# A batch's setup spread over the chunks of the batch before it

**Profiler page.** How to read it: one execution, slowest core, us unless ns; L and a number is a source line. 1 busy time by engine, 2 the same in 40 slices (tenths; PEclk the granted TensorE clock), 3 DMA queues, 4 the chain that set the end, 5 groups by cost and what they waited for, 6 DMA issues and landing times.

```text
span 1123.4 us, 23208 instructions
## 1 busy us (share of the span) xinstructions
PE 947.6 (84%) x10044; PEld 512.1 (46%) x10044; DVE 706.2 (63%) x1115; ACT 509.9 (45%) x831; POOL 247.4 (22%) x349
## 2 busy tenths in 40 slices
PE   3568898999787887998778979989999967887998
PEld 1346442345563422345545323456666645532345
DVE  7878634885685348875966378842323396636984
ACT  1034564564335555552345645533333323563553
POOL 6514000000550000003750004603545220001220
PEclk9588998999888989999789989999999999997999
DMA  8000000001200001013030003334666310001342
GB/s 339 6 1 2 2 1 1 38 39 57 87 2 2 2 1 38 39 57 106 2 95 2 1 1 120 143 121 144 216 206 200 139 42 3 3 1 38 116 138 80
DMA packets 27919, 73.89 MB, mean 66 GB/s; under 512 B 5285, under 2 KB 6569, under 8 KB 27690
## 3 DMA queue, kind: packets, MB, share of 16 engines
q1 hardware_dynamic: 19754, 48.29, 11.8%
q0 software_dynamic: 8064, 24.13, 6.8%
HBM read 36.22 MB, written 36.18 MB: 64 GB/s over the span
## 4 chain that ended last, share of the span: by engine, by line
PE 52%; DVE 20%; issue 5%; ACT 4%; DMA 1%; POOL 0%; SPq 0%; DVEq 0%; ACTq 0%
PE ps L1800 7%; PE ps L1633 7%; DVE arena L1168 5%; DVE m3part L1091 4%; PE ps L1903 4%; PE ps L1919 4%; PE ps L1620 3%; PE ps L1780 3%; PE ps L1784 3%; PE ps L1593 2%; PE ps L1731 2%; ACT prob L800 2%; PE ps L1586 2%; PE ps L1763 2%; DVE r_all L1192 2%
## 5 line engine op out<-in xcount | busy, mean ns | idle before, releaser
L1168 DVE TENSOR_REDUCE arena<-ps 128x16 bf16<-128x1024 f32 x132 | 161.0, 1220 | 88.5 <-PE ps L1731 78.4
L1091 DVE TENSOR_REDUCE m3part<-ps 128x2 f32<-128x1024 f32 x128 | 154.3, 1221 | 59.3 <-PE ps L1586 59.2
L842 ACT ACTIVATE prob<-ps 128x512 f32<-128x512 f32 (+1 forms) x288 | 147.8, 560 | 60.5 <-PE ps L1763 54.7
L800 ACT ACTIVATE prob<-ps 128x1024 f32<-128x1024 f32 x128 | 126.6, 1023 | 74.8 <-PE ps L1593 74.6
L1633 PE MATMUL ps<-arena 64*64 64x64 f32 x3840 | 136.7, 228 | 6.5 <-DVE arena L1135 3.1
L1633 PEld LDWEIGHTS ps<-arena 64*64 64x64 f32 x3840 | 125.9, 142 | 29.5 <-issue 12.7
L809 ACT ACTIVATE arena<-ps 128x512 f32<-128x512 f32 x96 | 56.9, 596 | 90.0 <-PE ps L1633 89.0
L464 POOL TENSOR_TENSOR arena<-xb,sb_const 128x512 f32<-128x512 f32 x7 | 7.7, 1097 | 390.9 <-DMA xb<-x 390.7
L902 ACT ACTIVATE prob<-ps 128x512 f32<-128x512 f32 x96 | 52.0, 595 | 81.2 <-PE ps L1903 81.2
L1586 PE MATMUL ps<-coef_t,g 64*128 64x512 bf16 x256 | 52.1, 425 | 41.0 <-DVE m3part L1091 34.9
L855 ACT ACTIVATE out_sb<-ps 128x512 f32<-128x512 f32 x64 | 38.2, 597 | 95.2 <-PE ps L1800 95.2
(11 more groups left out here) (293 smaller groups left out, 1427.9 us busy)
## 6 DMA issues: line engine op xcount, KB each, us to landing
out<-out_sb SPq DMA_DIRECT2D x32, 512.0 KB, 2.7
rows_dram<-o_even SPq DMA_DIRECT2D x12, 512.0 KB, 8.2
y_dram<-prob SPq DMA_DIRECT2D x12, 512.0 KB, 3.3
arena<-out SPq DMA_DIRECT2D x6, 512.0 KB, 5.3
ql_bd<-rows_dram SPq DMA_DIRECT2D x6, 512.0 KB, 5.4
kl_bd<-rows_dram SPq DMA_DIRECT2D x6, 512.0 KB, 5.5
arena<-out SPq DMA_DIRECT2D x8, 256.0 KB, 2.9
out<-arena SPq DMA_DIRECT2D x8, 256.0 KB, 2.0
```

Of the source, the lines that this page charges most:

```text
L800: act.activation(p3[:, a:a + 2, :].rearrange("p n (e c) -> p e n c", e=2), ps[:, bank:bank + 2, :].rearrange("p e (n c) -> p e n c", n=2), ...
L842: act.activation(p1[:, g, pp, 0:w], ps[:, 2 + pp % 2, 0:w], ACT.Exp).then_inc(S["p1_ready"], 1)
L1091: ins = dve.tensor_reduce(m3part[:, p:p + 2, u % CH], ps[:, bank:bank + 2, :], AX.X, ALU.max)
L1168: dve.tensor_reduce(halves[:, :, MAXROW:MAXROW + 8], ps[:, 0:2, :].rearrange("p a (h c) -> p a h c", c=LM), AX.X, ALU.max).then_inc(S["s1m ...
```

**Old kernel.**

| | us |
|---|---|
| median of 3 runs (lowest, highest) | 1118.07 (1117.2, 1119.72) |
| the profiled execution | 1126.27 |
| span in its trace | 1123.4 |
| TensorE matmul busy | 947.6 (84%) |
| VectorE busy | 706.2 (63%) |
| ScalarE busy | 509.9 (45%) |
| GpSimd busy | 247.4 (22%) |

**Reference program.**

```python
h = tok(x, kernel, bias)              # 16-step product of cos + i sin per point, then 2 -> 256
h = concatenate([h, txt], axis=1)     # (4, 4096 + 128, 256)
h = h + attn(layernorm(h))            # landmark attention: 16 heads, 64 landmarks
h = h + ffn(layernorm(h))             # 8 experts, top 2, low rank; on 2048 rows
...
def attn(hidden_states):
    q, k, v = split(hidden_states @ Wqkv + bqkv)          # q scaled by 16 ** -0.5
    q_l, k_l = mean of each 66 neighbouring tokens of q, k  # 64 landmarks
    attn1 = softmax(q @ k_l.T); attn2 = softmax(q_l @ k_l.T); attn3 = softmax(q_l @ k.T)
    out = attn1 @ (pinv(attn2) @ (attn3 @ v))             # pinv: 6 iterations
    return out @ Wout + bout
```

**Change tried.** Text rows and landmark sums of the next batch are made in the second chunk; its coefficients are turned in the ninth chunk and the drain; masks and query table in the drain for the second and third batch, and at the start of the fourth. The first batch keeps its setup at the start. The query table lies in bank 0 and the landmark scores in bank 1. ScalarE's sines of the next batch stand ahead of the copy of the turned matrix (`xt`); the points of the batch after next are loaded ahead of the stores; `klt` is a new tile. The core of the diff:

```diff
 # ScalarE
             def setup_sequence(b, last):
+                if first(b):
+                    for i in range(0, C9, 2):
+                        coefficient_rows(b, i)
+                    text_values(b)
                 for i, (g, bank) in enumerate(G_ORDER):
...
+                if not last:
+                    sines(b + 1)
                 act.wait_ge(S["xt_ps"], b + 1)
                 act.activation(xt, pinv_bank(0), ACT.Copy).then_inc(S["xt_sb"], 1)
...
             def batch(b, last):
-                setup_sequence(b)
-                if not last:
-                    sines(b + 1)
+                setup_sequence(b, last)
                 landmarks(b, last)
...
                 chunk(b, CH, 0, P, True, True, CH // 2 - 1)
+                u_copy(b, CH, 1, 0, P)
                 out_copy(b, CH - 1, 1, 0, CH // 2 - 1)
-                u_copy(b, CH, 1, 0, P)
+                if not last:
+                    coefficient_rows(b + 1, CH)
                 out_copy(b, CH - 1, 1, 1, CH // 2 - 1)
 # VectorE
                 if not last:
-                    own[0, 1] = [lambda: text_rows(b + 1)]
-                    own[1, 1] = [coefficients]
-                    own[CH - 1, 1] = [landmark_coefficient_parts]
-                    own[CH, 1] = own.get((CH, 1), []) + [lambda: residual_coefficient_parts(True)]
+                    own[0, 1] = [lambda: coefficients(b + 1), lambda: text_rows(b + 1)]
+                    own[1, 0] = [lambda: text_turned(b + 1), lambda: landmark_sums(b + 1)]
+                    own[1, 2] = [lambda: text_bias(b + 1)]
+                    own[1, 1] = [lambda: landmark_projections(b + 1)]
+                    own[CH - 1, 0] = [landmark_coefficient_parts]
+                    own[CH - 1, 1] = [lambda: residual_coefficient_parts(True)]
...
                 if b == NB - 2:
                     turned_rows(0)
+                elif not last:
+                    masked(b + 1, ql_bd, qlt, "qlbd_ready")
+                    masked(b + 1, kl_bd, klt, "klbd_ready")
+                if not last:
+                    coefficient_rows(b + 1, CH - 1)
...
                 text_out(b)
 # TensorE, in chunk(b, k)
+                if ahead and k == 1:
+                    pe.wait_ge(S["txn_ready"], b + 2)
+                    landmark_sums(b + 1)
+                    text_turned(b + 1)
+                if turned:
+                    coefficients_ahead(b + 1, 0)
+                    coefficients_ahead(b + 1, 1)
                 next_rows(1)
...
                 scores(b, k, 1, (0, 1), w, text)
                 values(b, k, 0, w)
+                if ahead and k == 1:
+                    pe.wait_ge(S["lm_sb"], b + 2)
+                    text_part(b + 1, ps[:, 6, :], 0, 512, "qk_ps")
...
+                if ahead and k == 1:
+                    pe.wait_ge(S["qkx_bias"], b + 2)
+                    text_part(b + 1, ps[:, 6, 0:256], 512, 256, "v_ps")
+                    landmark_projections(b + 1)
                 next_rows(0)
 # TensorE, in batch(b), the drain
                 project(b, CH - 1, 1, 0, (0, 1))
+                if b + 1 < NB:
+                    coefficients_ahead(b + 1, CH)
                 project(b, CH - 1, 1, 1, (0, 1))
+                if b + 1 < NB:
+                    coefficients_ahead(b + 1, CH - 1)
+                if b == 0:
+                    partition_sums()
+                if b < NB - 2:
+                    query_table(b + 1)
```

More of the change, by code:

```diff
@@ L234, in build @@
         qlt = sb("qlt", [P, 2, LM])
+        klt = sb("klt", [P, 2, LM])
         kl_bd = sb("kl_bd", [P, 2, 8, LM])
@@ L339, in build @@
             ang0_ready ang1_ready sin_ready var_ready sd_ready txvar_ready tc_ready tx_used
-            txn_ready txnt_ps txnt_sb coef_ps coef_act coef_dve qkx_ps qkx_sb qkx_bias lm_ps lm_sb qkxt_ps qkxt_sb
-            qkl_ps klbd_ready qlbd_ready g_ps g_first g_ready s2_ps s2_sub s2_exp xbd_ready xt_ps xt_sb
+            txn_ready txnt_ps txnt_sb coef_ps coef_act coef_dve qk_ps v_ps qkx_sb qkx_bias lm_ps lm_sb qkxt_ps qkxt_sb
+            qkl_ps qkl_sb klbd_ready qlbd_ready g_ps g_first g_ready s2_ps s2_sub s2_exp xbd_ready xt_ps xt_sb
             pi_pe pi_act pi_dve s3m_pe s3m_used m3_ready m3_ps g3_shift
@@ L362, in build @@
         LM_BANK = (2, 6)
-        G_ORDER = ((g3, 6), (g1, 2))
+        G_ORDER = ((g3, 0), (g1, 2))
         def half_of(t, hh, e):
@@ L380, in place_of, with coef_bank, coef_count, text_bank @@
             return 256 * (j % 2) + 128 * (j // 2)
-        COEF_BANKS = (0, 1, 6, 7)
         def first(v):
             return isinstance(v, int) and v == 0
+        COEF_BANKS = (0, 1, 6, 7)
+        COEF_AHEAD = (0, 1, 2, 3, 4, 5, 6, 8, 7)
+        def coef_bank(b, i):
+            if first(b):
+                return COEF_BANKS[i % 4]
+            return i % 2 if i < 6 else 2
+        def coef_count(b, i):
+            return C9 * b + (i if first(b) else COEF_AHEAD.index(i)) + 1
+        def text_bank(b):
+            return 2 if first(b) else 6
         FROM_ONE = """ud_pe out_ps out_stored0 out_stored1 s1m_used u_ready d_ready out_ready""".split()
@@ L586, in _ @@
             load_text(1)
+            load_points(2)
             for k in range(CH):
@@ L589, in _ @@
             store_text(0)
-            load_points(2)
+            load_points(3)
             load_text(2)
@@ L603, in _ @@
             store_text(1)
-            load_points(3)
             load_text(3)
@@ L768, in deviations, with coefficient_rows, text_values, setup_sequence @@
                     act.activation(fsd[:, 0, :], fmv[:, :, 1], ACT.Sqrt, bias=eps_col[:, :]).then_inc(S["r_sd"], 1)
[L770 to L776, removed]
-                act.activation(qkv_x[:, 512:768], ps[:, 4, 0:256], ACT.Copy).then_inc(S["qkx_sb"], 1)
+            def coefficient_rows(b, i):
+                act.wait_ge(S["coef_ps"], coef_count(b, i))
+                w = 512 if i < CH else P
+                act.activation(coef_t[:, 512 * i:512 * i + w], psb(coef_bank(b, i))[:, 0:w], ACT.Copy).then_inc(S["coef_act"], 1)
+            def text_values(b):
+                act.wait_ge(S["v_ps"], b + 1)
+                act.activation(qkv_x[:, 512:768], ps[:, 4, 0:256], ACT.Copy).then_inc(S["qkx_sb"], 1)
+            def setup_sequence(b, last):
+                if first(b):
+                    for i in range(0, C9, 2):
+                        coefficient_rows(b, i)
+                    text_values(b)
                 for i, (g, bank) in enumerate(G_ORDER):
@@ L858, in chunk @@
             def chunk(b, k, par, w, prev, before, i=0):
+                ahead = b + 1 < NB and k == CH
                 group(b, k, 0, 0, w)
@@ L863, in chunk @@
                     u_copy(b, k - 1, 1, 1 - par, 512)
+                if ahead:
+                    coefficient_rows(b + 1, 0)
                 group(b, k, 0, 2, w)
@@ L867, in chunk @@
                     out_copy(b, k - 2, par, 0, i)
+                if ahead:
+                    coefficient_rows(b + 1, 2)
                 group(b, k, 1, 0, w)
@@ L870, in chunk @@
                 u_copy(b, k, 0, par, w)
+                if ahead:
+                    coefficient_rows(b + 1, 4)
                 group(b, k, 1, 2, w)
@@ L874, in chunk @@
                     out_copy(b, k - 2, par, 1, i)
+                if ahead:
+                    coefficient_rows(b + 1, 6)
             def batch(b, last):
-                setup_sequence(b)
-                if not last:
-                    sines(b + 1)
+                setup_sequence(b, last)
                 landmarks(b, last)
@@ L984, in text_rows, with coefficients @@
                     S["txn_ready"], 1)
-            def coefficients():
+            def coefficients(b):
+                dve.wait_ge(S["sd_ready"], 2 * b + 2)
                 step(dve.reciprocal(rstd[:, :], sd[:, :]))
@@ L1027, in residual_coefficient_parts, with text_turned @@
                 dve.tensor_copy(t[:, :, c:c + 2], src).then_inc(S["tc_ready"], 1)
-            def setup_sequence(b):
[L1030 to L1043, removed]
+            def text_turned(b):
+                dve.wait_ge(S["txnt_ps"], b + 1)
+                dve.tensor_copy(txn_t[:, :, :], ps[:, text_bank(b), 0:256].rearrange("p (k c) -> p k c", k=2)).then_inc(
+                    S["txnt_sb"], 1)
@@ new lines, in coefficient_rows, with text_bias, landmark_sums @@
+            def coefficient_rows(b, i):
+                dve.wait_ge(S["coef_ps"], coef_count(b, i))
+                dve.tensor_copy(coef_t[:, 512 * i:512 * i + 512], psb(coef_bank(b, i))[:, 0:512]).then_inc(S["coef_dve"], 1)
+            def text_bias(b):
+                dve.wait_ge(S["qk_ps"], b + 1)
+                dve.tensor_tensor(qkv_x[:, 0:512], ps[:, 3 if first(b) else 6, :], bq_all[:, :], ALU.add).then_inc(
+                    S["qkx_bias"], 1)
+            def landmark_sums(b):
+                dve.wait_ge(S["lm_ps"], b + 1)
+                a = 0 if first(b) else 256
```

(185 more changed lines are left out.)

2 lines of the change are left out of this document (removed).

**Forecast.** It took each batch handover to be bound by one serial chain across TensorE, VectorE and ScalarE. Handovers 31 plus sines 9 minus moved work 21 gave 19 us saved, about 1098 us, range 1085 to 1112.

**Effect.** Run time stayed within half a per cent, up by 0.37%.

The change made the kernel slower: 1123.49 us (median of 20 runs, 1117.62 to 1128.78) against 1118.23 us (median of 20 runs, 1115.28 to 1125.59). The ratio is 1.0037 with a 95% interval of 1.002 to 1.0054, so 2 to 6 us lost where about 20 were forecast to be won.

What follows compares the result with a forecast made beforehand.

Steps and rivals of the forecast that it cites:

- the text work of the next batch in the second chunk: Second chunk: added VectorE copies (about 2.3 us) and waits for about 6 us more of TensorE cost about 4 us.
- the handovers: Batch to batch: emptying the serial chain gives back about 11 us at each of two, about 9 in the last batch.
- the sines: ScalarE's sines delay the inverse's first copy; run earlier, under VectorE's softmax, they save 3 us in each of three batches.
- the ninth chunk and the drain: Ninth chunk: 33 more transposes and waits cost about 3 us with TensorE full; the drain grows by about 1 us.
- The other side: In-order queues wait at every text step, second and ninth chunk grow 9 and 6 us: -14 us, 1132 us; slower 0.05.

**Why the prediction was wrong.**

**The main cause, which the prediction mis-sized.** It counted about 4 us for the text work of the next batch in the second chunk (landmark sums, turned text rows, text and landmark projections on TensorE, and VectorE's copies of them). The chunk grew by 9.3 us in each of three batches (11.5 to 20.8 us in the second), and the chunk after it by another 1.4 us at a lower granted clock: 32 us in all, where 12 were counted. The work and its waits stand in TensorE's list directly ahead of the row scores, the products whose maximum VectorE takes next, and VectorE's new copies stand ahead of that work. So TensorE's work and VectorE's fall one after the other instead of side by side: VectorE sat idle for 4.80 us and ScalarE for 6.74 us in one stretch. With nothing changed but the place, the same text work behind those row scores, the kernel took 1107.64 us instead of 1123.49, and 1.03% less than before the change; the second chunk fell to 15.7 us and the third to its old 10.5 us.

The failed step is that term of 4 us. The prediction named about 2.3 us of new copies and about 6 us more of TensorE, 8.3 us together, and charged about half of it without saying what would hide the rest. Nearly nothing was hidden: of the 9.3 us about 1.3 us are a lower clock during the landmark projections (3.0 us instead of the 1.7 that the same matmuls took with the work behind the row scores), and the other 8 us are close to the whole 8.3. TensorE was idle for 11.50 - 8.08 = 3.4 us of that chunk in the kernel before, nearly all of it while it waited for VectorE's maxima and copies (1.11, 1.59 and 0.62 us in the first profile). The work was not put into these waits but ahead of products that VectorE itself needed next. The Trainium skill (TensorE: Matmul & The Clock Gate, section "Architectural detail: the array is 16× 32×32, not 1× 128×128") calls ScalarE's and VectorE's queues strict first in, first out, and TensorE's a partial one that can pull weight loads ahead. The trace agrees with it as far as it goes: the first weight loads of the landmark projections began at 431.62 us, while the text projection's matmuls ran from 430.87 to 432.00. No row-score matmul passed the text work ahead of it: TensorE waited 1.46 us for the copies before the projection at 425.71 us, and the row scores behind it started at 427.63 us, although the maximum that had to free their bank had ended at 423.85.

**What the 9.3 us are.** With 72 of the 90 added matmuls left out, four others narrowed, and every wait kept in place, the chunk still took 15.5 us, 4 over before; with the remaining 18 behind the row scores as well, 13.0 us. So in this order about 5.3 us go with the work left out, 2.5 us with the small rest and its waits for VectorE's copies standing ahead of the row scores, and 1.5 us stay for the copies and the small matmuls. The waits alone were not measured. The amount costs less in the other order: behind the row scores the work left out is worth 2.7 us (15.7 against 13.0). With all the work behind the row scores the three second chunks took 12.8 us more than before and the third chunks no more, near the 12 us that the prediction counted. Its size would have been about right for another order of the lists.

**Right: the handovers.** They were counted at 11, 11 and 9 us, 31 in all, with 1 us for the drain already taken off at two of them. The chain from the text rows' add to the first key maximum fell from 17.8 and 16.8 us to 4.5 us in two batches, and by 10.3 us in the last: 35.9 us.

**Wrong: the sines.** The prediction counted 9 us because the chain of waits ran through ScalarE's sines up to the first copy of the inverse. It took a chain's one name for the only limit. In the timeline of the kernel before, the copy and VectorE's own work end nearly together:

```profile
308.58 1.22 DVE L1091 TENSOR_REDUCE m3part<-ps 128x2 f32<-128x1024 f32 x1
309.24 1.06 ACT L809 ACTIVATE arena<-ps 128x512 f32<-128x512 f32 x2
309.85 1.38 DVE L1128 SCALAR_TENSOR_TENSOR arena<-arena,id 128x512 f32<-128x512 f32 x1
```

VectorE's maximum ends at 308.58 + 1.22 = 309.80 us, and the inverse's first step on VectorE starts at 309.85: without the sines it could have started 0.05 us earlier. In the first batch the same gap is 0.26 us and in the third 0.04, so VectorE's own list left at most 0.35 us to win in all. After the change ScalarE's copy is early and VectorE still comes late:

```profile
304.36 0.81 DVE L962 CAST g<-split_r 128x512 bf16<-128x512 f32 x1
305.21 1.10 DVE L963 SCALAR_TENSOR_TENSOR g<-g,sb_const,split_r 128x512 bf16<-128x512 bf16 x1
305.30 0.60 ACT L836 ACTIVATE arena<-ps 128x512 f32<-128x512 f32 x1 [2.07 <-PE ps L1757]
306.23 1.21 DVE L1161 TENSOR_REDUCE m3part<-ps 128x2 f32<-128x1024 f32 x1
307.36 0.87 DVE L1198 SCALAR_TENSOR_TENSOR arena<-arena,id 128x512 f32<-128x512 f32 x1
```

The copy (L836) ends at 305.90 us, the step (L1198) starts at 307.36. With the sines put back alone the kernel took 1124.49 us, 1.0 us from 1123.49 and inside its spread.

**Somewhat high: the ninth chunk and the drain.** Counted were 3 us a batch for the transposes and about 1 us for the drain at two handovers, 11 us in all; measured are 2.5, 2.0 and 2.0 us for both together, 6.4 us.

**The other side, as named.** The prediction did name the way that came true, in-order queues that wait for each other at every step of the text work with the second chunk 9 us longer, and a gain of the sines that only moves. It put 6 us on the ninth chunk, where 2 were measured, and gave a slower kernel a chance of 1 in 20. A slip of 1 us in its sum (1118.07 - 19 is 1099, not 1098) changes nothing.

**What to carry to other kernels.**

Put work that is moved into another stage's gap behind whatever another engine waits for next; here the same work at the same stage made the kernel 0.4% slower ahead of the row scores and 1.0% faster behind them. Idle time of an engine over a stage is no room by itself: ask of each place in its list who waits for the instruction after it. And before a stretch of a chain is priced as a gain, look in the timeline at the other inputs of its end: one that is ready only 0.05 us earlier leaves only 0.05 us to win.

**What the runs showed of the hardware.**

The third chunk's 76 matmuls were busy for 10.38 us in the kernel before and 11.88 us in the changed one, with the granted clock at a mean of 1.00 and 0.88: part of it ran at 1.2 instead of 2.4 GHz. The clock had fallen at the end of the chunk ahead: it was 1.00 from 418.5 to 432.0 us and 0.53 from 432.0 to 435.0. In that chunk TensorE had been busy for 15.90 of 20.80 us with its work in pieces; with the same matmuls in a chunk of 15.90 us (14.60 us busy) the third chunk kept its full clock. In the kernel before, though, the clock stayed full after a chunk in which TensorE was busy for only 8.08 of 11.50 us. What decides it wasn't tried.

Earlier sines let GpSimd start its products earlier (L494, at 302.82 us), beside VectorE's split of the second table. There the cast (L962) took 0.81 us and the operation after it (L963) 1.10 us, while GpSimd multiplied (L501, four of them from 304.17 for 3.52 us):

```profile
302.82 1.26 POOL L494 TENSOR_TENSOR arena<-arena 128x512 f32<-128x512 f32 x1 [191.12 <-ACT arena L776]
304.17 3.52 POOL L501 TENSOR_TENSOR arena<-arena 128x256 f32<-128x256 f32 x4
```

In the other two batches with early sines they took 0.69 and 1.10 us, and 0.58 and 1.09 us. With the sines late, GpSimd starts at 310.71 us, after the split, and the same two take 0.43 and 0.75 us, as in the other two batches:

```profile
308.53 0.43 DVE L962 CAST g<-split_r 128x512 bf16<-128x512 f32 x1
308.99 0.75 DVE L963 SCALAR_TENSOR_TENSOR g<-g,sb_const,split_r 128x512 bf16<-128x512 bf16 x1
```

The Trainium skill (SBUF — State Buffer, section "Who interferes with whom") says that VectorE's casts in their two-port modes contend with GpSimd for a shared port pair, one waiting until the other is done. The 0.38 us that the cast lost here fit that. The operation after it, which is no cast, lost another 0.35 us; that no other engine's work mattered was not tried.
